# Regrouping TensorE's work between the score chunks of a second attention

### What is the reference?

```python
def _L0_attn_b_ref(x, Wq, bq, Wk, bk, Wv, bv, temperature):   # B, T, D, H = 4, 256, 256, 16 in its own setup
    b, t, d = x.shape
    h = temperature.shape[0]
    dh = d // h
    q = (x @ Wq + bq).reshape(b, h, dh, t)
    k = (x @ Wk + bk).reshape(b, h, dh, t)
    v = (x @ Wv + bv).reshape(b, h, dh, t)
    attn = jnp.einsum('bhdt,bhds->bhts', k, v) * temperature
    attn = jax.nn.softmax(attn, axis=-1)
    out = jnp.einsum('bhdt,bhts->bhds', q, attn)
    return out.reshape(b, t, d)

def _L0_ffn_ref(x, W_fc, W_proj):
    h = jnp.square(jax.nn.relu(jnp.einsum('bsd,fd->bsf', x, W_fc)))
    y = jnp.einsum('bsf,df->bsd', h, W_proj)
    ...   # five steps of a neuron: spikes of y, counted
    return jnp.sum(spks, axis=0) / NUM_STEPS

x = x + _L0_attn_a_ref(_layernorm(x), ...)
x = x + _L0_ffn_ref(_layernorm(x), ...)
x = x + _L0_attn_b_ref(_layernorm(x), ...)
x = x + _L0_ffn_ref(_layernorm(x), ...)
```

### What was edited?

The order of TensorE's work in the second phase changes, and with it the points at which ScalarE and GpSimd do theirs. The eight steps up come after chunks 4 and 7, four each, the eight steps down after chunks 20 and 22, four each. The last eight products of a tile come after chunks 9, 13 and 17 of the next iteration, as three, three and two; the first eight after chunks 25 and 29 of the tile's own iteration, as three and three, with the last two after chunk 1 of the next (for the first tile all of them come, as before, in the next iteration). ScalarE's rectifiers move from its chunks 0 and 4 to 2 and 6, its copy of the result from 20 to 22, and GpSimd's squares from heads 0 and 2 to 2 and 4.

```diff
-UP_B = [2, 3, 3, 4, 5, 6, 6, 7]
-
-DOWN_B = [18, 18, 19, 20, 20, 21, 22, 22]
-RELU_B, TAKE_Y_B, KEEP_B = [0, 4], 20, 16
+UP_B = [4, 4, 4, 4, 7, 7, 7, 7]
+
+DOWN_B = [20, 20, 20, 20, 22, 22, 22, 22]
+RELU_B, TAKE_Y_B, KEEP_B = [2, 6], 22, 16
...
-PROD_AT = [8, 8, 10, 10, 13, 13, 15, 15], [24, 24, 27, 27, 29, 29, 31, 31]
+PROD_AT = [9, 9, 9, 13, 13, 13, 17, 17], [25, 25, 25, 29, 29, 29]
+PROD_NEXT = 1
...
                     for n, at_c in enumerate(CARRIED):
                         if i1 == 0 and c == at_c:
                             product(0, 0, n)
+                    if i1 is not None and i1 > 0 and c == PROD_NEXT:
+                        for n in range(len(PROD_AT[1]), HALF):
+                            product(i1, 0, n)
                     for n, at_c in enumerate(PROD_AT[0]):
                         if i1 is not None and c == at_c:
                             product(i1, 1, n)
...
-                    if t == 0 and f is not None:
-                        square(T + f, 0)
                     if t == 1 and i1 is not None:
                         weigh_q(i1, 1 - par, 1)
...
                     if t == 2 and f is not None:
+                        square(T + f, 0)
+                    if t == 4 and f is not None:
                         square(T + f, 1)
                     if 3 <= t <= 6:
                         count(2 * t - 4, 2 * t - 3)
```

### What did one profiled run look like?

One profiled execution on the slowest core, in us unless ns is written; L12 is line 12 of the kernel. 1 busy time (PEld: TensorE's weight loads), 2 busy tenths in 40 slices (PEclk: granted clock), 3 DMA queues, 4 the chain that ended last, 5 costly groups with the idle time before them and its releaser, 6 DMA issues. The chain is left out here.

```text
span 2605.2 us, 39695 instructions
## 1 busy us (share of the span) xinstructions
PE 2278.2 (87%) x12672; PEld 1100.7 (42%) x12672; DVE 2465.3 (95%) x4455; ACT 2313.7 (89%) x2718; POOL 1430.0 (55%) x2442
## 2 busy tenths in 40 slices
PE   5788888877878787878788999999999999999998
PEld 2245555534444443444342434444443443443444
DVE  5799999999999999999999999999999999999995
ACT  4898989999999999999998999889889889989984
POOL 0147777775665666566554345445545545544545
PEclk8899999999999999999999999999999999999999
DMA  7612222131511111101111111111111111111110
GB/s 211 141 41 70 62 67 73 52 85 51 121 45 45 33 35 45 45 25 43 53 40 54 43 42 47 41 36 50 42 32 50 45 33 46 46 36 42 47 30 17
DMA packets 191191, 140.82 MB, mean 54 GB/s; under 512 B 92419, under 2 KB 177925, under 8 KB 190982
## 3 DMA queue, kind: packets, MB, share of 16 engines
q1 hardware_dynamic: 190662, 137.69, 19.5%
q10 hardware_dynamic: 320, 0.59, 0.1%
HBM read 92.04 MB, written 41.94 MB: 51 GB/s over the span
## 5 line engine op out<-in xcount | busy, mean ns | idle before, releaser
L1092 DVE TENSOR_SCALAR_CACHE_REDUCE big<-score 128x1024 f32<-128x1024 f32 x1952 | 2261.4, 1216 | 57.0 <-PE score L827 39.9
L1342 ACT ACTIVATE big<-big,low 128x2048 f32<-128x2048 f32 x976 | 1948.5, 1999 | 78.2 <-POOL low L1517 77.1
L896 PE MATMUL score<-big,shared 128*128 128x512 bf16 x2048 | 625.4, 398 | 178.2 <-DVE big L1092 129.0
L1517 POOL TENSOR_SCALAR low<-nmax 128x1 f32<-128x1 f32 x976 | 255.6, 262 | 692.6 <-DVE big L1092 656.1
L827 PE MATMUL score<-shared 128*128 128x512 bf16 x2048 | 560.2, 383 | 28.1 <-DVE big L1092 23.6
L811 PE MATMUL bank_g<-big,qw 128*32 128x512 f32 x4096 | 491.9, 598 | 0.0
L896 PEld LDWEIGHTS score<-big,shared 128*128 128x128 bf16 x2048 | 159.8, 99 | 442.7 <-DVE big L1092 299.6
L827 PEld LDWEIGHTS score<-shared 128*128 128x128 bf16 x2048 | 163.3, 98 | 393.8 <-DVE big L1092 266.8
L786 PEld LDWEIGHTS bank_f<-norms,w_fc_sb 128*128 128x128 f32 x2048 | 276.0, 192 | 71.1 <-ACT hid L1319 31.8
L797 PE MATMUL bank_f<-w_proj_sb,hid 128*128 128x256 f32 x1024 | 274.9, 383 | 32.2 <-ACT hid L1319 32.1
L786 PE MATMUL bank_f<-norms,w_fc_sb 128*128 128x128 f32 x2048 | 290.5, 278 | 9.9 <-ACT hid L1319 8.8
(11 more groups left out here) (144 smaller groups left out, 1474.2 us busy)
## 6 DMA issues: line engine op xcount, KB each, us to landing
shared<-q_parts SPq DMA_DIRECT2D x256, 64.0 KB, 2.4
shared<-kb_parts SPq DMA_DIRECT2D x256, 64.0 KB, 2.2
shared<-vb_parts SPq DMA_DIRECT2D x256, 64.0 KB, 2.2
big<-k_parts SPq DMA_DIRECT2D x32, 256.0 KB, 8.9
kb_parts<-pieces SPq DMA_DIRECT2D x96, 64.0 KB, 1.6
vb_parts<-pieces SPq DMA_DIRECT2D x96, 64.0 KB, 1.6
shared<-in_x SPq DMA_DIRECT2D x32, 128.0 KB, 2.4
shared<-v_rows SPq DMA_DIRECT2D x32, 128.0 KB, 2.3
```

The source lines that it names most:

```text
L896: last = mm(score_a(turn, c)[:, k * BANK:(k + 1) * BANK], qstack[:, par, h, :], head_keys(b, h)[:, col:col + BANK], start=True, stop=True)
L1092: v.tensor_scalar(dst, src, -1.0, INF, ALU.mult, ALU.min, accum_out=top).then_inc(done, 1)
L1342: a.activation(row, row, ACT.Exp, bias=low[:, par, t:t + 1], scale=-1.0, accum_out=esum[:, par, t, 0:1]).then_inc(done, 1)
L1517: g_.tensor_scalar(low[:, par, t:t + 1], nmax[:, par, t, 0:1], nmax[:, par, t, 1:2], -INF, ALU.min, ALU.max) \
```

### How fast was the old version?

| what | value |
|---|---|
| time, median of 3 | 2620.88 us (2613.78 to 2621.21) |
| the profiled execution | 2607.03 us, span 2605.2 us |
| busy over the span | TensorE 2278.2 us (87%), VectorE 2465.3 us (95%), ScalarE 2313.7 us (89%), GpSimd 1430.0 us (55%) |
| busy from 1500 to 1800 us | TensorE 293.56 us, VectorE 291.50 us, ScalarE 270.27 us, GpSimd 147.26 us |
| granted TensorE clock from 1500 to 1800 us | 1.00 of full speed |

### What happened to the run time?

The kernel now needs 1.2% more time.

The changed kernel takes 2643.98 us (median of 4, 2641.73 to 2648.8), the kernel before 2617.33 us (median of 4). The ratio is 1.0125, with a 95% interval of 1.0104 to 1.0146: slower by about 33 us (27 to 38). The two medians by themselves lie 26.65 us apart.

A forecast was written before the change was run, and what follows sets the result against it. VectorE was taken to bound the second attention, idling 1.09 us a tile for TensorE's scores; about 0.75 us of that was to go, 24 us in all, giving 2597 us, with a range of 2584 to 2618.

The forecast's parts named there:

- VectorE bounds the phase, and its only wait is for scores; 1.09 us a tile is what can be won: Second attention: VectorE passes all score chunks and idles only for TensorE's scores, 1.09 us a tile, some 35 us over 32 tiles.
- Three products and four chunks of scores take TensorE 4.6 us, VectorE needs 4.6 for four chunks, so threes four chunks apart hold even: TensorE's product groups: three products, about 2.75 us, with four chunks make some 4.6 us, equal to VectorE's 4.6.
- the opposing sum: Three score buffers hold 3.4 us, a burst may take 3.8; four 0.4 us stalls a tile, about 2637 us; slower: chance 0.11.
- Nine fewer switches free 1.1 us of TensorE per tile: TensorE: product groups from eight to six, feed-forward steps from eleven to four, freeing about 1.1 us a tile.
- Fours of feed-forward steps give TensorE time to refill: Second attention: fours of 1.8 us, with the pairs at 17 and 1, let TensorE refill the score buffers.
- Rectifiers and squares wait no longer than before: Rectifiers and squares were to wait no longer than before, the squares on GpSimd having slack; no size given.

### Why was the prediction wrong?

The kernel got slower because three products in a row keep TensorE from bringing scores for longer than three filled score buffers keep VectorE busy. In the changed kernel a group of three starts at 1825.34 us, right after TensorE has filled the last free buffer. VectorE is then 0.67 us into chunk 11 (begun at 1824.67); 11, 12 and 13 last it until 1828.18, 2.84 us. The three products take 2.72, the next scores 0.54, the hand-over 0.10 (scores done about 1828.60, taken at 1828.70): 3.36 us. The 0.52 us that are missing are just the gap in VectorE's row. A pair takes 1.86 us instead of 2.72 and, by the same sum, would have been in time by 0.34.

The largest gap, 0.88 us behind the group after chunk 9, is the same sum with less in the buffers. That group starts at 1820.16 us, when TensorE is only two chunks ahead: VectorE takes up chunk 8 at 1820.27 and is done with 9 at 1822.64, 2.48 us after the start, and 3.36 less 2.48 is 0.88.

With the threes as the only difference to the kernel before, the time rose by 0.97% (interval 0.63 to 1.31), against 1.25% (1.04 to 1.46) for the whole change; with nothing altered in the change but one chunk of scores put inside each three, it fell to 0.34% (0.20 to 0.48) under the kernel before.

Step by step:

- *VectorE bounds the phase, and its only wait is for scores; 1.09 us a tile is what can be won.* The bound and the wait are right. Before and after, its chunks take 1216 ns; from 1500 to 2400 us its labelled waits all end on TensorE's scores, 25.5 us before and 44.0 after. Of the 1.09 us the kernel with the threes cut in two and one left 0.58 (13.6 us over 754 chunks). The Trainium skill (Perfetto Trace Analysis, Optimization Strategy) says that the same gap coming back on the engine that should be saturated can mean too few buffers in PSUM or SBUF. The gap does come back here: 0.52 us at 1828.70 and again at 1868.24, one tile on. That a fourth score buffer would close it is not shown: no run had one.
- *Three products and four chunks of scores take TensorE 4.6 us, VectorE needs 4.6 for four chunks, so threes four chunks apart hold even.* This is the step that failed. The balance over four chunks is right, and a group lasted 2.72 us for an estimated 2.75. But a balance over a period supposes that TensorE can carry its lead over the period, and the lead ends at three chunks: TensorE stood idle 0.46 us ahead of the group after chunk 13, waiting for a buffer, and the 0.52 us came behind it. Time that is left ahead of a burst cannot be saved up beyond the buffers. The prediction also gave the opposing sum: buffers that hold 3.4 us, a burst with scores and hand-over of 3.8, four stalls of 0.4 us, 1.6 us a tile and 2637 us. That is the mechanism that the kernel followed, with 1.92 us of gaps a tile and 2643.98 us. That the sum came so near is in part luck: both its terms were too large by 0.4 to 0.6 us (2.84 and 3.36 were measured), and three large gaps came in place of four equal ones.
- *Nine fewer switches free 1.1 us of TensorE per tile.* Sized wrongly, and worth nothing here. It rested on a single step down that seemed to hold TensorE 0.56 us, where a further one takes 0.44; but the scores behind that step were waiting for a buffer (VectorE had it until 1814.70 us, they began at 1814.77), and with only the products regrouped a single step goes on to the next scores in 0.43 us. By the rows only the two product groups fewer save anything: a pair takes 1.86 us, 0.14 more than twice the 0.86 that one product adds to a row, and the chunk of scores ahead of a group 0.53 instead of 0.44. That makes some 0.5 us a tile, as an estimate. And what was saved went into waiting at full buffers: TensorE's waits for a free buffer rose from 11.0 to 43.1 us in 900 us, 0.5 to 1.9 us a tile. With four switches more per tile, two products and one in place of three, the kernel was faster.
- *Fours of feed-forward steps give TensorE time to refill.* Only by their places. In the change they add next to nothing to what the threes cost: a tile takes 39.54 us with them and 39.50 with the threes alone (reciprocals at 1794.21 and 1833.71 in that trace). With the pairs of products in their old places they made the kernel 1.7% slower, chiefly since the four after chunk 7 then stands one chunk ahead of two pairs: VectorE's gaps there were 0.73 and 0.45 us, where the kernel before has one of 0.25.
- *Rectifiers and squares wait no longer than before.* The runs bear it out as far as the time goes. TensorE's waits for a rectifier were 4.9 us from 1500 to 2400 us before and none after; with threes alone, rectifiers and squares unmoved, VectorE's gaps were 0.84, 0.52 and 0.52 us, with everything moved 0.88, 0.52 and 0.52.

TensorE's busy share over the span did not show any of this: it is 87% before and after. From 1500 to 2400 us TensorE counts as busy 881.02 of 900 us before, 856.64 after the change and 894.10 with the groups cut in two and one, and the fullest of the three is the fastest: a less busy TensorE was one that stood at full buffers. The Trainium skill (Trainium Kernel Development and Optimization, Performance Expectations) calls matmul busy time a bad metric for how close a kernel is to its roofline, because matmuls are pipelined; how close this kernel is to it, no run here shows.

### What carries over to other kernels?

When one engine feeds another through a few buffers and does other work in between, size each interruption against what the filled buffers hold at that moment, less the time to bring the next piece: here 2.84 less 0.54 less 0.10, about 2.2 us, so a pair of products fits behind full buffers and three don't. Then do the same sum over two or three interruptions that stand close together, and let no balance over a longer period stand in for it. A switch saved on an engine that then waits at full buffers is worth nothing; and before a row is read as the price of a switch, see whether the row behind it was waiting for a buffer.

### What did the runs show of the hardware?

With the products of the changed kernel in four groups of four, the kernel took 2794.78 us, and the second of the four gaps of a tile was 2.38 us, where the plain ones are 1.38. Windows of that run (length; busy us and records of PE, PEld, DVE, ACT, POOL; granted TensorE clock; DMA share; GB/s):

```profile
1811.00:1816.00 5.00, 2.97 (x13) 0.75 (x11) 4.89 (x9) 4.46 (x5) 0.97 (x3) 1.00 0.00 0
1816.00:1819.00 3.00, 2.64 (x8) 0.47 (x12) 3.00 (x7) 2.25 (x3) 0.81 (x4) 0.52 0.00 0
...
1821.00:1860.00 39.00, 34.54 (x222) 14.79 (x214) 32.39 (x59) 30.67 (x32) 16.81 (x32) 1.00 0.15 42
```

TensorE's timeline there (start us, us), then around the next group:

```profile
1816.31 2.09 PE L828 MATMUL score<-shared 128*128 128x512 bf16 x4 [0.69 <-DVE big L1096]
1818.33 4.22 PE L812 MATMUL bank_g<-big,qw 128*32 128x512 f32 x32
1822.48 1.47 PE L828 MATMUL score<-shared 128*128 128x512 bf16 x6
...
1829.96 3.64 PE L812 MATMUL bank_g<-big,qw 128*32 128x512 f32 x32
1833.53 1.47 PE L828 MATMUL score<-shared 128*128 128x512 bf16 x6
```

From 1811 to 1816 us TensorE had little but scores to bring and came to stand at full buffers, busy 2.97 of 5 us; from 1816 to 1819 its granted clock was 0.52, near the lower of its two levels (1.2 of 2.4 GHz), and the group that began there held it 4.15 us instead of 3.57. That is 0.58 of the 1.0 us; the last chunk of scores ahead of the group took 0.96 us (1817.37 to 1818.33) instead of 0.53, which is the rest. The Trainium skill (TensorE: Matmul & The Clock Gate, What's actually happening) says that the throttled state is the default and that activity releases it; this stretch agrees with it, as the clock is back at 1.00 from 1821 us, in the midst of the group. But from 1835.46 to 1840.58 us of the same run TensorE stood at full buffers too, with waits of 0.47 to 0.54 us ahead of each chunk, and its granted clock from 1830 to 1840 us was 1.00; so what tips it is not shown. In the changed kernel itself the granted clock is 1.00 from 1500 to 2400 us, so the clock has no part in the longer tiles.
